# Feed forward: additions to the residual one position earlier, second products of a new chunk in two steps, seven projection tiles ahead of it

## What was changed

VectorE adds a finished chunk to XRES one position earlier: the first token tile in the turn of the chunk's last second product, the other a position later. TensorE makes the next chunk's held back second products in two steps, those of the first token tile at its position 2 and those of the second tile at position 3. Ahead of the feed forward stand seven projection tiles instead of six, of which VectorE sums three instead of six; from the fourth tile on ScalarE copies and GpSimd adds. The transposes of the three first token tiles stand behind tiles 3, 5 and 6 instead of 3, 4 and 5, and a third input tile of the feed forward is loaded ahead.

```diff
--- before.py
+++ after.py
@@ -175,15 +175,15 @@
 
 PRING = 8
 
-PRE_XTR = (3, 4, 5)
-MIXTILES = {1: 6, 3: 7, 6: 8, 8: 9, 11: 10, 13: 11, 16: 12, 18: 13, 21: 14, 23: 15}
+PRE_XTR = (3, 5, 6)
+MIXTILES = {1: 7, 4: 8, 7: 9, 10: 10, 13: 11, 16: 12, 18: 13, 20: 14, 23: 15}
 MIXPOS = 25
 W2_AT = (9, 11, 13, 15)
 
 
 def mixed():
 
-    for j in range(6):
+    for j in range(7):
         yield "tile", j
     for p in range(MIXPOS):
         yield "pos", p
@@ -599,8 +599,8 @@
             if j < 5:
                 s.wait_ge(SF["xn"], j - 1)
             oload(j + 6)
-        if j in (5, 8):
-            k = 3 if j == 5 else 4
+        if j in (5, 8, 12):
+            k = {5: 3, 8: 4, 12: 5}[j]
             s.wait_ge(S["pv"], P.steps)
             s.wait_ge(S["stx%d" % k], 16)
             ffn_xin(s, g, SF, dst, k)
@@ -786,10 +786,10 @@
             ffn_pe(t, g, SF, SB_, 0, j, j + 1)
             continue
         t.wait_ge(S["epi"], 4 * (DC - 1) + j // 4 + 1)
-        if 2 <= j < 8:
+        if 2 <= j < 5:
             t.wait_ge(S["oadd"], j - 1)
-        elif j >= 8:
-            t.wait_ge(S["ocopy"], j - 7)
+        elif j >= 5:
+            t.wait_ge(S["ocopy"], j - 4)
         for half in range(2):
             for c in range(DC):
                 i = t.matmul(SC[j % 2][:, half * 512:(half + 1) * 512],
@@ -866,6 +866,13 @@
     s.wait_ge(S["pv"], P.steps)
     s.wait_ge(S["proj"], 8 * DC)
     s.wait_ge(SF["xpad"], 1)
+    def ocopy(j):
+
+        s.wait_ge(S["oproj"], j + 1)
+        if j >= 5:
+            s.wait_ge(S["oadd"], j - 1)
+        s.activation(g["ST%d" % (j % 2)][:], SC[j % 2][:], AF.Copy).then_inc(S["ocopy"], 1)
+
     at, _ = bank_turns()
     ffn_xln(s, g, SF, 0)
     ffn_xln(s, g, SF, 1)
@@ -873,23 +880,19 @@
         ffn_xev(s, g, SF, j, turn_bank(at, ("t", j)))
         if j == 0:
             ffn_xln(s, g, SF, 2)
-    def ocopy(j):
-
-        s.wait_ge(S["oproj"], j + 1)
-        if j >= 8:
-            s.wait_ge(S["oadd"], j - 1)
-        s.activation(g["ST%d" % (j % 2)][:], SC[j % 2][:], AF.Copy).then_inc(S["ocopy"], 1)
-
+        if j < 2:
+            ocopy(3 + 2 * j)
+            ocopy(4 + 2 * j)
     tile = None
     for what, p in mixed():
         if what == "tile":
-            tile = p
+            tile = p if p >= 7 else None
         else:
             if p >= SLAG and (p - SLAG) % 8 == 0:
 
                 s.wait_ge(S["oproj"], 4 * ((p - SLAG) // 8 + 1))
             ffn_act(s, g, SF, SB_, 0, p, p + 1)
-            if tile is not None and tile >= 6:
+            if tile is not None:
                 ocopy(tile)
                 tile = None
 
@@ -980,12 +983,12 @@
     p_.memset(free_ap(g["XQT"], 0, [[XW, DC], [1, 1]]), 0.0).then_inc(SF["xpad"], 1)
     for j in range(3):
         ffn_xrs(p_, g, SF, j)
-    p_.wait_ge(S["oadd"], 6)
+    p_.wait_ge(S["oadd"], 3)
     for what, j in mixed():
         if what == "pos":
             ffn_pool(p_, g, SF, SB_, 0, j, j + 1)
-        elif j >= 6:
-            p_.wait_ge(S["ocopy"], j - 5)
+        elif j >= 3:
+            p_.wait_ge(S["ocopy"], j - 2)
             p_.wait_ge(S["ldo%d" % (j % 8)], 16 * (j // 8 + 1))
             x = (g["AXIN"] if j % 8 < 4 else g["XO"])[:, (j % 4) * D:(j % 4 + 1) * D]
             p_.tensor_tensor(x, g["ST%d" % (j % 2)][:], x, OP.add).then_inc(S["oadd"], 1)
@@ -1240,7 +1243,10 @@
         if what == "pos":
             ffn_dve(v, g, SF, SB_, 0, j, j + 1)
             continue
-        if j >= 6:
+        if j >= 3:
+            if j == 3:
+                ffn_xscale(v, g, SF, 2)
+                ffn_xround(v, g, SF, 2)
             continue
         v.wait_ge(S["oproj"], j + 1)
         v.wait_ge(S["ldo%d" % (j % 8)], 16 * (j // 8 + 1))
@@ -1249,7 +1255,7 @@
 
         if j < 3:
             ffn_xstat(v, g, SF, j)
-        if 1 <= j < 4:
+        if 1 <= j:
             if j == 1:
                 v.wait_ge(S["pv"], P.steps)
             ffn_xscale(v, g, SF, j - 1)
@@ -1312,7 +1318,7 @@
 
     for p in range(POS + 2):
         j = prelude_at(p + 8)
-        if j is not None and j > 4 and p % 16 == 8:
+        if j is not None and j > 5 and p % 16 == 8:
             ffn_xin(s, g, S, src, j)
         if p % HC == 20 and p // HC < NTC:
             i = p // HC
@@ -1371,13 +1377,13 @@
                           start=(d == 0), stop=(d == DC - 1))
         mm.then_inc(S["h"], 1)
 
-    def second(m):
+    def second(m, ks=(0, 1)):
         i, ch = m // HC, m % HC
         if i == 0 and ch % 8 == 0:
             t.wait_ge(S["ldw2_%d" % (ch // 8)], 16)
         if m % 4 == 0:
             t.wait_ge(S["hq"], m // 4 + 1)
-        for k in range(2):
+        for k in ks:
             for half in range(2):
                 if ch == 0 and i:
                     t.wait_ge(S["yev"], 4 * (i - 1) + 2 * k + half + 1)
@@ -1387,7 +1393,7 @@
                               start=(ch == 0), stop=(ch == HC - 1))
         if ch == HC - 1:
             mm.then_inc(S["y"], 1)
-        elif m % 4 == 3:
+        elif m % 4 == 3 and 1 in ks:
             mm.then_inc(S["hqfree"], 1)
 
     for p in range(lo, hi):
@@ -1399,9 +1405,13 @@
             t.wait_ge(SB_["bar_sync"], k_bar)
 
         if m >= 0 and m % HC == 2:
-            second(m - 2)
-            second(m - 1)
-        if m >= 0 and m % HC >= 2:
+            for q in range(3):
+                second(m - 2 + q, (0,))
+        elif m >= 0 and m % HC == 3:
+            for q in range(3):
+                second(m - 3 + q, (1,))
+            second(m)
+        elif m >= 0 and m % HC > 3:
             second(m)
         j = prelude_at(p)
         if j is not None and p % HC in XTR_AT:
@@ -1521,13 +1531,13 @@
 
     for p in range(lo, hi):
         m = p - HC - LAG
-        if m >= HC and m % HC < 2:
-
-            i = m // HC - 1
-            if m % HC == 0:
+        if m >= HC - 1 and (m + 1) % HC < 2:
+
+            i = (m + 1) // HC - 1
+            if (m + 1) % HC == 0:
                 v.wait_ge(S["y"], i + 1)
                 v.wait_ge(S["ldr%d" % (i % 2)], 16 * (i // 2 + 1))
-            for k in (m % HC,):
+            for k in ((m + 1) % HC,):
                 for half in range(2):
                     o = (i % 2) * 2 * D + k * D + half * 512
                     v.scalar_tensor_tensor(g["XRES"][:, o:o + 512], g["f_y%d" % (2 * k + half)][:],
```

## What the kernel has to compute

```python
x = x + attn_a(layernorm(x))          # causal, 16 heads of 64, projection W_out at its end
x = x + ffn(layernorm(x))
x = x + attn_b(layernorm(x))          # differential attention, projection Wo at its end
x = x + ffn(layernorm(x))

def ffn(x):                           # w1: 4096x1024, w2: 1024x4096
    h = bit_linear(x, w1)             # activations rounded to 8 bits per token, ternary weights
    h = depthwise_conv1d(h, conv_w, conv_b)   # 3 taps along the sequence
    h = silu(h)
    return bit_linear(h, w2)
```

## The kernel as it stood

| | us |
|---|---|
| time before, median of 3 runs (lowest to highest) | 2497.8 (2497.67 to 2504.57) |
| the profiled execution's own time | 2496.88 |
| its span, slowest of the 8 cores (lowest core) | 2495.3 (2476.5) |
| busy in the span: PE, ACT, DVE, POOL | 2190.2, 1769.6, 1557.7, 600.6 |

### Profiler output for the unedited kernel

One profiled execution on the slowest core, in us unless ns is written; L12 is line 12 of the kernel. 1 busy time (PEld: TensorE's weight loads), 2 busy tenths in 40 slices (PEclk: granted clock), 3 DMA queues, 4 the chain that ended last, 5 costly groups with the idle time before them and its releaser, 6 DMA issues.

```text
span 2495.3 us, 54592 instructions; the slowest of 8 cores (2476.5 to 2495.3 us)
## 1 busy us (share of the span) xinstructions
PE 2190.2 (88%) x17540; PEld 1257.4 (50%) x17540; DVE 1557.7 (62%) x3383; ACT 1769.6 (71%) x2363; POOL 600.6 (24%) x572
## 2 busy tenths in 40 slices
PE   3978888869799999996889999999997989999998
PEld 1434433434565555553445555555554555555553
DVE  2467788826787878772525454454435788788772
ACT  2557778874577777774459999999993677777765
POOL 2232212202222222323222222222101322222322
PEclk9999989979899999998899999999998989999999
DMA  7566666645401111003411000000214601111000
GB/s 209 183 197 209 206 200 216 199 136 178 179 10 52 52 52 44 35 35 132 148 59 35 19 19 18 19 2 2 62 43 144 230 16 52 52 52 43 35 35 34
DMA packets 102999, 227.09 MB, mean 91 GB/s; under 512 B 8130, under 2 KB 57412, under 8 KB 101700
## 3 DMA queue, kind: packets, MB, share of 16 engines
q1 hardware_dynamic: 102724, 223.61, 27.5%
HBM read 181.64 MB, written 41.94 MB: 90 GB/s over the span
## 4 chain that ended last, share of the span: by engine, by line
PE 59%; DVEq 10%; DVE 9%; issue 8%; ACT 8%; DMA 3%; POOL 1%; SPq 1%; ACTq 1%; POOLq 0%
PE f_y L1384 13%; PE f_h L1368 11%; PE s L700 7%; PE o0b L722 5%; ACT PR L862 5%; PE m0b L660 4%; PE s L648 4%; PE s L795 4%; DVEq L1546 3%; PE o1b L722 3%; PE m0a L660 2%; PE o2b L722 2%; DVE T L1544 2%; ACT HS L1454 1%; DVE XRES L1533 1%
## 5 line engine op out<-in xcount | busy, mean ns | idle before, releaser
L862 ACT ACTIVATE PR<-s,LC 128x1024 bf16<-128x1024 f32 (+1 forms) x832 | 839.6, 1068 | 159.9 <-PE s L700 118.8
L1368 PE MATMUL f_h<-XQT,W1T 128*128 128x258 bf16 x4096 | 545.4, 279 | 39.1 <-DVE U L1547 32.8
L1384 PE MATMUL f_y<-W2T,HQ 128*128 128x512 fp8e4 x2048 | 523.6, 385 | 43.9 <-DVE XRES L1533 32.7
L1368 PEld LDWEIGHTS f_h<-XQT,W1T 128*128 128x128 fp8e4 x4096 | 402.6, 99 | 196.5 <-issue 62.0
L1437 ACT ACTIVATE T<-f_h,CONVB,CONVP 128x256 f32<-128x256 f32 x512 | 285.6, 558 | 253.1 <-PE f_h L1368 248.3
L700 PE MATMUL s<-QT,KT 64*128 64x512 bf16 (+3 forms) x1664 | 325.2, 386 | 48.4 <-ACT PR L862 44.9
L1544 DVE SCALAR_TENSOR_TENSOR T<-f_h,CONVP,T 128x256 f32<-128x256 f32 x512 | 245.0, 478 | 170.9 <-ACT T L1437 155.3
L1498 POOL TENSOR_TENSOR HS<-HS,SB 128x1024 f32<-128x1024 f32 x128 | 253.4, 2010 | 342.1 <-ACT SB L1476 342.1
L1384 PEld LDWEIGHTS f_y<-W2T,HQ 128*128 128x128 bf16 x2048 | 195.6, 98 | 233.2 <-issue 85.0
L1547 DVE SCALAR_TENSOR_TENSOR U<-f_h,CONVP,T 128x256 f32<-128x256 f32 x512 | 247.6, 484 | 39.6 <-issue 1.7
L1446 ACT ACTIVATE HS<-U 128x256 f32<-128x256 f32 x512 | 219.5, 429 | 39.2 <-DVE U L1547 38.4
(11 more groups left out here) (166 smaller groups left out, 2559.9 us busy)
## 6 DMA issues: line engine op xcount, KB each, us to landing
WU<-w SPq DMA_DIRECT2D x64, 512.0 KB, 5.5
AXIN<-w SPq DMA_DIRECT2D x44, 512.0 KB, 4.7
AXIN<-x SPq DMA_DIRECT2D x24, 512.0 KB, 5.9
WST<-wqkv SPq DMA_DIRECT2D x24, 512.0 KB, 7.8
AXIN<-xb SPq DMA_DIRECT2D x24, 512.0 KB, 4.3
W1T<-w1q SPq DMA_DIRECT2D x8, 1024.0 KB, 14.4
W2T<-w2q SPq DMA_DIRECT2D x8, 1024.0 KB, 6.4
XRES<-xa SPq DMA_DIRECT2D x8, 1024.0 KB, 5.4
```

The lines of the kernel that those rows point to most:

```text
L862: s.activation(free_ap(PR, (n % PRING) * 1024 + r * 128, w), free_ap(SC[n % 2], r * 128, w), AF.Exp, scale=0.125, bias=LC[:, 28 + c % 2:29 ...
L1368: mm = t.matmul(g["f_h%d" % turn_bank(at, ("h", n))][:, 0:XW], W1T[:, d * DH + ch * 128:d * DH + (ch + 1) * 128], XQT[:, x0 + d * XW:x0 + ...
L1384: mm = t.matmul(g["f_y%d" % (2 * k + half)][:], HQ[:, (m % QRING) * TCH + k * 128:(m % QRING) * TCH + (k + 1) * 128], W2T[:, ch * D + half ...
```

## Timing with the edit

Faster: a run takes 2.3% less time than it did.

The changed kernel takes 2442.3 us (median of 4 runs, 2440.39 to 2450.76) against 2499.0 us before in the same runs: 56.7 us less, ratio 0.977 with a 95% interval of 0.9743 to 0.9797. The forecast was 2462 us with a range from 2444 to 2486: faster, as forecast, but by more than the range allowed. The profiled execution took 2442.05 us; the cores' spans lie between 2429.2 and 2440.5 us. Some executions of every kernel are disturbed, with a lower granted clock and a longer time on some of the cores; every ratio in this document is of undisturbed ones, while a median can have disturbed ones in it.

What follows compares the result with a forecast made beforehand. The prediction took TensorE to bound the feed forward, busy about 60 of each 66 us of a chunk. Its terms, 32.7 + 8 - 8 + 3, made 36 us won and 2462 us, range 2444 to 2486.

Steps and rivals of the forecast that it cites:

- the XRES wait: TensorE's idle time at 14 chunk borders before second products, until the XRES additions: 2.3 us each, all 32.7 us to go.
- The forecast start of the second pair of additions: At the chunk border, VectorE's second pair of XRES additions would start near 892.7 instead of 896.02 us.
- The gain from the clock: Behind the border waits, half of the borders lose up to 2 us to a low clock; 8 us counted as won.
- The 8 us given back to VectorE: In shorter chunks, with VectorE 54 us busy, first products' waits for the convolution should grow, costing 8 us.
- The strongest way to slower: At 14 borders, early additions delay a convolution, moving the 2.3 us wait there and adding about 1 us: 2512 us; slower 0.04.
- The seven tiles: Ahead of the feed forward, first position starts near 593.3 us with one tile fewer left: about 1.5 us won, twice, 3 us.

## Review

### Why the time fell by more than was forecast

**The main cause.** At 12 of the 14 chunk borders TensorE had stood idle for 2.4 us and 0.3 us (32.7 us in all) until VectorE had added the finished chunk to the residual. With the additions one position earlier that wait is gone, and with it the low clock that followed it. In the chunks 31 us of idle time and 31 us at 1.2 GHz disappeared, the latter worth up to half of itself. With a wait of 2.8 us put back into the changed kernel at 12 borders, and nothing else changed, the time was that of before again (ratio 1.0002), with 48.5 us of low clock in the chunks instead of 0.9. With the additions alone put back late the kernel took 2462.6 us instead of 2442.3, and 12.2 of the 32.7 us of wait were back: the two steps hide the rest by themselves. With the second products alone put back in one step it took 2447.5 us, with 1.0 us of wait. With six projection tiles ahead instead of seven it took 2453.0 us.

**That TensorE bounds the feed forward, and the XRES wait is what to take away:** right in the sum. The forecast counted 32.7 us, and 30.7 us of idle time went from the chunks. It had spread them over 14 borders with 2.3 us each; the trace has them at 12, with 2.6 us each or more, and a wait of 2.1 us at the other two for HQ, the rounded input of the second products from ScalarE, which stayed. The forecast start of the second pair of additions, right behind the end of the convolution that the first pair had followed before, is what the trace shows (876.63 us, the convolution ending at 876.71).

**The gain from the clock, put at 8 us:** this is the step that failed, by size. The reading was right that the products behind the wait ran slow, and half of the borders at up to 2 us, as it read them, would have made up to 14 us; it counted 8 and nothing ahead of the chunks. Over all cores the low clock went from 85.7 to 40.1 us in the stretches that the change touches, worth up to 22.8 us: 15.6 at the borders and 7.2 ahead of chunk 0's addition. At one border before, eight second products took 2.82 us behind the wait; ten take 2.32 us there now. The Trainium skill's page "TensorE: Matmul & The Clock Gate", section "HAM oscillation — how this bites in real kernels", reckons the penalty as the time at the low clock times (1 - 1.2/2.4), its half. By that rule the traces agree: 22.8 us and 31.7 us of idle time make 54.5 of the 57.0 us by which these stretches shortened. If only the low clock is counted in which TensorE was busy, 22.8 becomes 19.8 us.

**The 8 us given back to VectorE:** this failed as well. VectorE's 54 us of work were taken as leaving no slack in a shorter chunk. But a chunk still lasts 63 us, and TensorE's wait for the convolution stayed: 32.8 us before, 32.9 after, each on its slowest core. In the inner chunks of one feed forward on core 7 it went from 6.0 to 6.9 us. The terms of the forecast make 35.7 us, and 57.0 were won: of the 21.3 us between them 14.8 are the clock (22.8 for 8) and 8 are this, less 1.0 us (31.7 of idle time for 32.7) and 0.5 us (2.5 that neither account holds, where the tiles had 3). The strongest way to slower, convolutions held up behind the early additions, costs one wait of 0.45 us at a border, where it had been 0.29.

**The seven tiles, put at 3 us:** this term was too small. From the first tile to the last they won 1.5 us over both leads (174.5 to 173.0); the first position starts 33.3 us behind the first tile, and 33.2 had been forecast. Not forecast was what follows: with six tiles ahead there is one wait of 7.2 us for the convolution and a clock of 0.92 in the next 110 us; with seven the longest wait is 3.4 us and the clock 0.97. Altogether the tiles won 5.2 us in the traces, and some 10 us by the ratios of the times (0.9811 with six, 0.977 with seven), whose intervals overlap. From the first tile to chunk 0's addition the low clock is 49.4 us with six and 39.2 with seven, in the mean over the cores, so most of the 5.2 us is the clock; that the shorter longest wait is what spares it is read from these stretches, and no run isolated it.

**What stays open:** what the two steps are worth; the medians are 2447.5 us with one step and 2442.3 with two, but the intervals of their ratios overlap. In the traces one step has 1.2 us more idle time in the chunks and 4.6 us more low clock, all of it behind the last border, on 13 of 16 passages (eight cores, two feed forwards) against 2 of 16. Both kernels wait 2.1 us for HQ there, and why the clock falls so much more often in one of them is not shown. 2.5 us of the 57.0 are in neither account, or 5.5 us with the clock at 19.8. An estimate for them: on core 7 the second product behind a piece of wait took 0.38 us, where a further one in a run adds 0.21 us (four take 1.02); over 26 pieces that makes 4.4 us. No run isolated it.

### What to carry to other kernels

A wait of TensorE that comes back at each tile border costs more than its length if matmuls behind it take longer than the same ones elsewhere. Compare their durations in the timeline, take the mean of the time at the low granted clock over all cores, and count up to half of it on top of the wait. And before an engine is said to have no slack for an operation that moves, look for its idle stretch at the place where the operation will stand: here VectorE had 1.59 us free just where 1.40 us were needed.

### What the runs showed of the hardware

In this kernel a wait of TensorE of 2.4 us, coming back every 66 us, was enough to bring the clock down in most cases, and waits for the additions in pieces of 0.6 us and less were not. The figures are for 12 borders on eight cores, 96 passages, from chunk 0's addition to chunk 6's. With one wait of 2.36 us and one of 0.28 (before) the granted clock fell to 1.2 GHz in 61 of them, each time between 3.3 and 6.1 us after the addition's start; on core 7 the wait ends 4.3 us after it. With one of 2.55 to 3.6 us (put back into the changed kernel) it fell in 76. With 0.6 and 0.3 us (additions late, two steps), and with no wait for the additions, it fell in none. Up to chunk 7's addition the low clock was 32.2, 48.5, 6.8 and 0.9 us in these four. Whether it is the length of the longest piece or of the whole wait that counts, no run separates.

The length of the wait alone does not settle it. Behind the last border, where each of these kernels waits 2.1 us for HQ, the clock fell in 6, 8, 16 and 2 of 16 passages in the same order. Which borders of before have it differs from core to core.
